# Queries computed with their features on the partitions, in a fused attention and MLP kernel on one core

## The edit

A query tile becomes two heads by 256 tokens, with the weights as the stationary operand, so that features come out on the partitions. The turn on TensorE and its two-sided copy go. The rotary halves lie on different partitions now: VectorE multiplies by sine into `sinq`, two DMAs move its halves into `turned`, and GpSimd adds `turned` to the whole tile. `QT` becomes a ring of six pairs, with the two heads interleaved, and one DMA brings the maxima of both. The row scores get a second bank, `S1B`, that the turned tile had. The first four queries use four banks. Some loads move to ScalarE's queue, a 128x2048 tile is set to zero by GpSimd at the start, and several steps of the lists change places.

```diff
-        QT = pair(attn, "QT", [P, NH, SEQ])
+        QT = pair(attn, "QT", [P, RING, SEQ, 2])
-        Qt = one(attn, "Qt", [P, 2, G4, P])
-        rtmp = one(attn, "rtmp", [P, G4, ROPE])
+        Qt = one(attn, "Qt", [P, LEAD, 2, SEQ])
+        sinq = one(attn, "sinq", [ROPE, LEAD, 2, SEQ])
+        turned = one(attn, "turned", [P, LEAD, 2, SEQ])
...
-        S1, ST0, ST1, Q, QTp, F, U, O = (ps[:, i, :] for i in range(8))
+        S1A, ST0, ST1, Q, S1B, F, U, O = (ps[:, i, :] for i in range(8))
+        ST, S1 = (ST0, ST1), (S1A, S1B)
...
             def query(t, dq, bank=Q):
-                t.need(pe, rope_mul, 8, dq if dq >= LEAD or t.b > 0 else dq - 1)
-                rows, heads = slice(i * P, (i + 1) * P), slice(g * G4, (g + 1) * G4)
-                w1h, w1l, w2s, w2l = (a[:, heads, :].rearrange("p h f -> p (h f)") for a in (*Wq1, Wq2s, Wq2l))
-                f32r_matmul3(pe, bank, ql1[0][:, rows], ql1[1][:, rows], w1h, w1l, True, False)
-                pe.matmul(bank, lhsT=ql2[:, rows], rhs=w2s, start=False, stop=False, skip_group_check=True)
-                pe.matmul(bank, lhsT=ql2[:, rows], rhs=w2l, start=False, stop=True,
-                          skip_group_check=True).then_inc(q_full, 1)
-
-            def turn_query(t, dq):
-                t.need(pe, qtok_done, 8, dq + 1)
-                t.need(pe, qT_lo, 8, dq)
-                for j in range(G4):
-                    last = turn(QTp[:, j * P:(j + 1) * P], Qt[:, dq % 2, j, :])
-                last.then_inc(qt_full, 1)
+                for j in range(2):
+                    h, cols = 2 * idx + j, bank[:, j * SEQ:(j + 1) * SEQ]
+                    f32r_matmul3(pe, cols, Wq1[0][:, h, :], Wq1[1][:, h, :], ql1[0][:], ql1[1][:], True, False)
+                    pe.matmul(cols, lhsT=Wq2s[:, h, :], rhs=ql2[:], start=False, stop=False, skip_group_check=True)
+                    last = pe.matmul(cols, lhsT=Wq2l[:, h, :], rhs=ql2[:], start=False, stop=True, skip_group_check=True)
+                last.then_inc(q_full, 1)
...
             def row_scores(n, i):
-                if 2 * n + i > 0:
-                    pe.wait_ge(max_done, 2 * n + i)
+                if n > 0:
+                    pe.wait_ge(max_done, 2 * n + i - 1)
                 for j in range(2):
-                    last = pe.matmul(S1[:, j * SEQ:(j + 1) * SEQ], lhsT=QT[0][:, 2 * s + j, i * P:(i + 1) * P],
+                    last = pe.matmul(S1[i][:, j * SEQ:(j + 1) * SEQ], lhsT=QT[0][:, slot, i * P:(i + 1) * P, j],
                                      rhs=kT[0][:, b % 2, :], start=True, stop=True)
...
             def q_nope(t, dq, bank=Q):
-                copy(Qt[:, dq % 2, :, 0:KVL], bank.rearrange("p (h f) -> p h f", f=P)[:, :, 0:KVL]) \
-                    .then_inc(qnope_done, 1)
-            def q_turned(t, dq):
-                copy(QT[0][:, g * G4:(g + 1) * G4, i * P:(i + 1) * P], QTp.rearrange("p (h q) -> p h q", q=P)) \
-                    .then_inc(qT_hi, 1)
+                copy(Qt[0:KVL, dq % LEAD, :, :].rearrange("p h q -> p (h q)"), bank[0:KVL, :]).then_inc(qnope_done, 1)
+            def q_split(n):
+                act.wait_ge(qnope_done, n + 1)
+                act.wait_ge(qtok_done, n + 1)
+                copy(QT[0][:, n % RING, :, :].rearrange("p q j -> p j q"), Qt[:, n % LEAD, :, :]).then_inc(qT_hi, 1)
...
             def rope(t, dq, bank=Q):
+                t.need(dve, q_full, 8, dq + 1)
+                t.need(dve, swapped[dq % LEAD], 64, 32 * (dq // LEAD))
+                r = bank[KVL:P, :].rearrange("p (h q) -> p h q", h=2)
+                cos_f, sin_f = (cs_s[KVL:P, a, :].unsqueeze(1).broadcast_to([ROPE, 2, SEQ]) for a in range(2))
+                dve.tensor_tensor(sinq[:, dq % LEAD, :, :], r, sin_f, ALU.mult).then_inc(sin_done, 1)
+                dve.tensor_tensor(Qt[KVL:P, dq % LEAD, :, :], r, cos_f, ALU.mult).then_inc(rope_mul, 1)
+
+            def q_rest(n):
+                dve.wait_ge(qT_hi, n + 1)
+                hi, lo = (a[:, n % RING, :, :].rearrange("p q j -> p j q") for a in QT)
+                minus(lo, Qt[:, n % LEAD, :, :], hi).then_inc(qT_lo, 1)
...
             def rope_sum(t, dq):
                 t.need(pool, rope_mul, 8, dq + 1)
-                dst = Qt[:, dq % 2, :, KVL:P]
-                pool.tensor_tensor(dst, dst, rtmp[:], ALU.add).then_inc(qtok_done, 1)
+                t.need(pool, swapped[dq % LEAD], 64, 32 * (dq // LEAD + 1))
+                t.need(pool, qnope_done, 8, dq + 1)
+                dst = Qt[:, dq % LEAD, :, :]
+                pool.tensor_tensor(dst, dst, turned[:, dq % LEAD, :, :], ALU.add).then_inc(qtok_done, 1)
...
+            pool.memset(turned[:], 0.0).then_inc(turned_zero, 1)
...
             def max_rows(n, i):
-                for j in range(2):
-                    sp.dma_start(QT[0][SPARE:KVL, 2 * s + j, i * P:(i + 1) * P].bitcast(F32),
-                                 negmax[:, n % 2, i, j:j + 1].bitcast(F32)).then_inc(row_set[n % 2], 16)
+                sp.dma_start(QT[0][SPARE:KVL, n % RING, i * P:(i + 1) * P, :].bitcast(F32),
+                             negmax[:, n % 2, i, :].bitcast(F32)).then_inc(row_set[n % 2], 16)
+
+            def swap(n):
+                sp.wait_ge(sin_done, n + 1)
...
+                for a in range(2):
+                    sp.dma_start(turned[P - (a + 1) * ROPE // 2:P - a * ROPE // 2, n % LEAD, :, :],
+                                 sinq[a * ROPE // 2:(a + 1) * ROPE // 2, n % LEAD, :, :]).then_inc(swapped[n % LEAD], 16)
```

More of the change, by code:

```diff
@@ L50 @@
 CT = CHUNK // P
-G4 = 4
 HG = 8
 LEAD = 4
+RING = 6
 LAST = NB * PAIRS
@@ L211, in build @@
         un_done, us_hi, us_lo = sem("un_done"), sem("us_hi"), sem("us_lo")
-        q_full, qt_full, f_full = sem("q_full"), sem("qt_full"), sem("f_full")
+        q_full, f_full = sem("q_full"), sem("f_full")
         qnope_done, rope_mul, qtok_done = sem("qnope_done"), sem("rope_mul"), sem("qtok_done")
         qT_hi, qT_lo = sem("qT_hi"), sem("qT_lo")
+        turned_zero, cs_loaded, sin_done = sem("turned_zero"), sem("cs_loaded"), sem("sin_done")
+        swapped = [sem(f"swapped_{p}") for p in range(LEAD)]
         f_hi, f_lo = sem("f_hi"), sem("f_lo")
@@ L256, in unit_views @@
             w, r = UNITS[u]
-            bank = ps[:, SWB[u % 3], :]
+            bank = ps[:, SWB[u], :]
             if w < 2:
@@ L276, in turn, with keep_warm @@
                 return pe.matmul(dst, lhsT=src, rhs=ident[:], is_transpose=True, start=True, stop=True)
-            def keep_warm(count):
+            def keep_warm(count, bank=S1A):
                 for _ in range(count):
-                    pe.matmul(S1[:, 0:SEQ], lhsT=warm[:, 0:P], rhs=warm[:], start=True, stop=True)
+                    pe.matmul(bank[:, 0:SEQ], lhsT=warm[:, 0:P], rhs=warm[:], start=True, stop=True)
             def join_query(g, part):
@@ L348, in query @@
             def query(t, dq, bank=Q):
[L350 to L351 removed]
+                idx = dq % PAIRS
                 if idx == 0:
@@ L372, in row_scores @@
             def row_scores(n, i):
-                b, s = divmod(n, PAIRS)
-                pe.wait_ge(qT_hi, 8 * b + 2 * (s // 2) + i + 1)
-                if s == 0 and i == 0:
+                b, slot = n // PAIRS, n % RING
+                pe.wait_ge(qT_hi, n + 1)
+                if n % PAIRS == 0 and i == 0:
                     pe.wait_ge(f_lo, 5 * b + 4)
-                if 2 * n + i > 0:
-                    pe.wait_ge(max_done, 2 * n + i)
+                if n > 0:
+                    pe.wait_ge(max_done, 2 * n + i - 1)
@@ L385, in key_scores @@
             def key_scores(n, k):
-                b, s = divmod(n, PAIRS)
-                pe.wait_ge(qT_lo, 8 * b + 2 * (s // 2) + 2)
-                pe.wait_ge(row_set[n % 2], 64 * (n // 2 + 1))
+                b, slot = n // PAIRS, n % RING
+                pe.wait_ge(qT_lo, n + 1)
+                pe.wait_ge(row_set[n % 2], 32 * (n // 2 + 1))
                 if n > 0:
                     pe.wait_ge(exp_done, 2 * n + k - 1)
-                keys, heads = slice(k * P, (k + 1) * P), slice(2 * s, 2 * s + 2)
-                q_hi, q_lo = (a[:, heads, :].rearrange("p h q -> p (h q)") for a in QT)
+                keys = slice(k * P, (k + 1) * P)
+                q_hi, q_lo = (a[:, slot, :, :].rearrange("p q j -> p (q j)") for a in QT)
                 f32r_matmul3(pe, ST[k], kT[0][:, b % 2, keys], kT[1][:, b % 2, keys], q_hi, q_lo, True, True) \
@@ L430, in turn_unit @@
                     pe.wait_ge(rope_mul, LAST)
[L431 to L434, removed]
+                    pe.wait_ge(qnope_done, LAST)
+                elif u == 6:
+                    pe.wait_ge(max_done, 2 * LAST)
+                elif u > 1:
+                    pe.wait_ge(sw_lo, u - 1 if u < 6 else u - 2)
                 for k in range(KT):
@@ L451, in step @@
                     row_scores(n + 1, 0)
+                    row_scores(n + 1, 1)
                 if n + LEAD < LAST:
                     query(t, s + LEAD)
```

(89 more changed lines are left out.)

59 lines of the change are left out of this document (20 added, 39 removed).

## What the kernel has to compute

```python
# x: (8, 256, 256); 16 heads; q and k of a head are 128 + 64 (rotary) wide; kv latent is 64 wide
def attn(h):
    q_latent = _layernorm(h @ q_a_w.T, q_a_ln_w, q_a_ln_b)                 # 192
    q_nope = (q_latent @ q_b_w.T).reshape(B, S, N_HEADS, D_NOPE)
    q_rope = (q_latent @ q_rope_w.T).reshape(B, S, N_HEADS, D_ROPE)
    kv_mixed = h @ kv_a_w.T
    kv_latent, k_rope = (kv_mixed[..., :KV_LORA], kv_mixed[..., KV_LORA:])
    kv_latent = _layernorm(kv_latent, kv_a_ln_w, kv_a_ln_b)
    kv_dec = (kv_latent @ kv_b_w.T).reshape(B, S, N_HEADS, D_NOPE + D_V)
    k_nope, v = (kv_dec[..., :D_NOPE], kv_dec[..., D_NOPE:])
    q_rope = q_rope * cos + _rotate_half(q_rope) * sin                     # k_rope the same
    scores = jnp.einsum('bqhd,bkhd->bhqk', q, k) * scale
    probs = jax.nn.softmax(scores, axis=-1)
    return jnp.einsum('bhqk,bkhd->bqhd', probs, v).reshape(B, S, -1) @ o_w.T

x = x + attn(_layernorm(x))
x = x + ffn(_layernorm(x), ...)      # silu(gate) * up, spline weights, inner width 1024
x = x + conv_block(_layernorm(x), ...)
x = x + ffn(_layernorm(x), ...)
```

## Where the time went without the edit

| | before |
|---|---|
| median of the timed runs | 811.6 us |
| the profiled execution | 812.95 us |
| its span | 811.1 us |
| PE, busy | 758.3 us (93%) |
| DVE, busy | 440.9 us (54%) |
| ACT, busy | 362.1 us (45%) |
| POOL, busy | 236.9 us (29%) |
| DMA packets | 64536, of which 49632 under 512 B |

### Its profile

One profiled execution on the slowest core, in us unless ns is written; L12 is line 12 of the kernel. 1 busy time (PEld: TensorE's weight loads), 2 busy tenths in 40 slices (PEclk: granted clock), 3 DMA queues, 4 the chain that ended last, 5 costly groups with the idle time before them and its releaser, 6 DMA issues.

```text
span 811.1 us, 12763 instructions
## 1 busy us (share of the span) xinstructions
PE 758.3 (93%) x4320; PEld 609.5 (75%) x4320; DVE 440.9 (54%) x1000; ACT 362.1 (45%) x728; POOL 236.9 (29%) x251
## 2 busy tenths in 40 slices
PE   8697989899999999989887899999999999999997
PEld 7464767667676766867655788888788888888886
DVE  3464557557566656656563635455276665445332
ACT  3244656564754746566463523333223333333331
POOL 6724545364554555555251100000000000000000
PEclk9988999999999999999998999999999999999999
DMA  9400131212113131131311120000000000000000
GB/s 286 182 1 15 15 87 28 74 27 67 35 28 77 26 87 28 19 82 29 78 24 47 25 119 1 0 0 1 1 1 2 0 1 1 1 27 26 0 27 26
DMA packets 64536, 32.41 MB, mean 40 GB/s; under 512 B 49632, under 2 KB 57440, under 8 KB 64224
## 3 DMA queue, kind: packets, MB, share of 16 engines
q1 hardware_dynamic: 64336, 31.37, 14.8%
q10 hardware_dynamic: 144, 0.33, 0.1%
HBM read 26.03 MB, written 2.23 MB: 35 GB/s over the span
## 4 chain that ended last, share of the span: by engine, by line
PE 71%; ACT 6%; DVE 6%; DMA 5%; issue 5%; POOL 3%; SPq 3%; DVEq 0%; ACTq 0%; POOLq 0%
PE ps L77 19%; PE ps L78 18%; PE ps L79 18%; PE ps L404 5%; PE ps L276 4%; DMA ctrl_s<-in_ctrl 3%; PE ps L381 3%; ACT E L655 2%; ACT sprod L606 1%; DVE negmax L887 1%; DMA wqb_s<-in_wqb 1%; DMA rB<-rdram 1%; PE ps L362 1%; PE ps L361 1%; PE ps L567 1%
## 5 line engine op out<-in xcount | busy, mean ns | idle before, releaser
L887 DVE TENSOR_REDUCE negmax<-ps 128x2 fp32r<-128x512 f32 x128 | 88.1, 688 | 97.5 <-PE ps L381 95.6
L1043 DVE SCALAR_TENSOR_TENSOR htmp<-ps,silu 128x512 f32<-128x512 f32 x64 | 44.3, 692 | 142.9 <-PE ps L79 133.0
L606 ACT ACTIVATE H_hi<-htmp 128x512 fp32r<-128x512 f32 x80 | 50.6, 632 | 127.5 <-DVE htmp L1043 127.5
L761 ACT ACTIVATE silu<-ps 128x512 f32<-128x512 f32 x80 | 47.9, 598 | 108.6 <-PE ps L79 108.6
L1244 POOL TENSOR_TENSOR mrstd<-mvare,half 128x4 f32<-128x4 f32 x12 | 16.0, 1332 | 268.1 <-DVE mvare L1020 268.0
L381 PE MATMUL ps<-kT_hi,QT_hi 128*128 128x256 f32 x256 | 58.7, 311 | 32.5 <-ACT QT_hi L606 17.6
L381 PEld LDWEIGHTS ps<-kT_hi,QT_hi 128*128 128x128 f32 x256 | 41.3, 193 | 50.2 <-ACT QT_hi L606 25.5
L655 ACT ACTIVATE E<-ps 128x512 f32<-128x512 f32 x128 | 70.9, 593 | 8.9 <-PE ps L79 7.3
L1206 POOL TENSOR_TENSOR rows_s<-rows_s,sprod 128x768 f32<-128x768 f32 x40 | 73.9, 1848 | 3.2 <-ACT sprod L606 2.9
L1157 POOL TENSOR_TENSOR Qt<-Qt,rtmp 128x256 f32<-128x256 f32 x64 | 47.2, 738 | 89.9 <-DVE rtmp L913 89.9
L79 PE MATMUL ps<-Wd_hi,H_lo 128*128 128x256 f32 x256 | 72.4, 283 | 0.0
(11 more groups left out here) (169 smaller groups left out, 1984.9 us busy)
## 6 DMA issues: line engine op xcount, KB each, us to landing
rB<-rdram SPq DMA_DIRECT2D x64, 128.0 KB, 3.0
basis_s<-in_basis SPq DMA_DIRECT2D x8, 768.0 KB, 5.0
QT_hi<-negmax SPq DMA_DIRECT2D x256, 0.5 KB, 2.0
Wn<-rows_s SPq DMA_DIRECT2D x8, 384.0 KB, 3.2
wo_s<-in_wo SPq DMA_DIRECT2D x1, 2048.0 KB, 15.7
out_x<-X SPq DMA_DIRECT2D x4, 512.0 KB, 2.9
wqb_s<-in_wqb SPq DMA_DIRECT2D x2, 768.0 KB, 8.9
X<-in_x SPq DMA_DIRECT2D x1, 1536.0 KB, 19.3
```

Of the source, the lines that this page charges most:

```text
L606: return act.activation(dst, src, ACT.Copy, **kw)
L761: act.activation(silu[:, j % 2, :], mG[:, j % 2, :], ACT.Silu).then_inc(silu_done, 1)
L887: dve.tensor_reduce(negmax[:, n % 2, i, :], S1.rearrange("p (j k) -> p j k", k=SEQ), AX.X, ALU.max, negate=True).then_inc(max_done, 1)
```

## Timing with the edit

The kernel now needs 4.8% more time.

The changed kernel takes 850.8 us (median of 4 runs, 846.7 to 856.4) against 811.8 us for the kernel before: a ratio of 1.0481, with a 95% interval of 1.041 to 1.0551. It is slower by 4.8%. The profiled execution took 856.43 us, with a span of 854.6 us. Every ratio in this document compares executions in the fast state alone: one of 1817.19 us (of the kernel without swap DMAs, lists as changed) and one of 837.62 us (of the kernel with both moves and a small sum) were slow and are in the medians given, but not in the ratios.

What follows compares the result with a forecast made beforehand. Attention was taken as bound by TensorE's ordered list. Turns 28 plus row-score waits 10, less 3 for the query and 6 for the start, gave 29 us or 783 us; predicted 784 us, range 766 to 806.

Steps and rivals of the forecast that it cites:

- The turns take 28 us: On TensorE in attention: four transposes, 0.43 us a step on the chain, go away, saving 28 us over 64 steps.
- The query costs the same: On TensorE: five 512-column matmuls (1.15 us) become ten of 256 (1.2 us), a loss of up to 3 us.
- Half of the row scores' waits, 10 us, come back: In attention: second bank and longer ring lead recover about half of 19.4 us of row-score waits, some 10 us.
- The start takes 6 us more: At the start: the zeroed tile and the first swaps and sums in a row lengthen it, 6 us allowed.
- VectorE's products grow to 0.69 us each, and GpSimd's sum to 1.5: Per attention step: two rotary products grow from 0.41 to about 0.69 us each, GpSimd's sum from 0.74 to about 1.5.
- the swap by DMA has four steps to land in: In attention: the DMA swap of the rotary halves has four steps to land; no cost was counted for it.
- what is added lies mostly beside the path: In attention: added VectorE work (0.56 us a step), GpSimd's doubled sum and the swap lie mostly off the path.
- The way to the other side: Steps end on the in-order VectorE and GpSimd chain, waiting 0.8 us more: 51 us, about 834 us; slower given 0.09.

Runs made afterwards that it cites:

- both moves and a small sum: Changed kernel with Us_lo back in its old place, QT_hi split two pairs ahead instead of three, GpSimd's sum cut from 512 to 16 elements: 829.5 us, ratio 1.0174.

## Review

### Why the prediction was wrong

The forecast was 784 us (766 to 806), faster with a chance of 0.82. The kernel took 850.8 us.

**Main cause.** The halves of the rotary features change places by DMA (the swap), and this DMA is waited for inside in-order lists that have far less lead than the four steps of the query. With two calls put back near their old places in the lists (below), taking out only the swap DMAs and the waits on them moved the kernel from 841.2 us (ratio 1.0385) to 803.5 us (0.9865). That is 5.2 points (hundredths of the time of the kernel before), as much as the whole loss of 4.8%. With the lists as changed, taking out the swap gave 2.2 points (834.3 us, ratio 1.0262). These variants leave out the sine part of the queries.

How the swap acts was read from the trace and not tested apart. VectorE's sine product, 0.57 us of issue by SyncE, 2.00 us until the DMA has landed and 1.28 us of GpSimd's sum form one serial run. In the stretch that was followed, GpSimd waited for it ahead of the spline sums, and ScalarE for those sums ahead of the exponentials. ScalarE's waits for spline sums fell from 39.6 to 19.6 us with the swap out, but TensorE's own waits for exponentials only from 15.8 to 14.7 us, so this path does not carry the whole loss.

**Second cause, and how the two hid each other.** The change also reordered the lists. VectorE makes the low half of the outputs' operand behind its rotary products, so TensorE stood idle 65.0 us for it (4.9 us before), and ScalarE splits a query three pairs ahead instead of two. In the kernel before, moving VectorE's call alone cost 2.3% (831.1 us). In the changed kernel, moving it back alone gave nothing (852.7 us), moving ScalarE's back gave 1.4 points (841.7 us), and both gave no more (841.2 us, 1.0 point). With the swap out, the two orders together were worth 4.0 points (834.3 us against 803.5 us, ratios 1.0262 and 0.9865). So swap and list order each hid the other: either alone gave 1.0 to 2.2 points, both together 6.2. That fits two limits of nearly the same length side by side.

**Point by point.**

- "The turns take 28 us", less up to 3 for the query: right in size, as a net of 25. The kernel with both calls put back, no swap, no sine product and GpSimd's sum cut to 16 elements took 783.7 us, and its matmul engine was busy 27.0 us less than before (731.3 against 758.3), with the changed kernel's 4412 matmuls. That its time is the forecast's 784 us is chance: it leaves out work that the forecast counted in.
- "The query costs the same": right where the granted clock was at its upper level. The 256-column matmuls followed each other every 0.12 us there, ten to a step, and every 0.21 us where it was at the lower one.
- "Half of the row scores' waits, 10 us, come back": right in kind, and too small. Their waits for the query tile and the maxima went from 31.6 us to 2.8 us. In the changed kernel it did not help: TensorE met the next late operand instead. In the kernel of 783.7 us, with the same two banks, its idle time as a whole was 7.0 us less than before (45.8 against 52.8).
- "The start takes 6 us more": too much. The key scores began under 2 us later.
- "VectorE's products grow to 0.69 us each, and GpSimd's sum to 1.5": right in size (0.69 each, and 1.29). What was missed is that the subtraction for the query's low half now reads two inputs from SBUF instead of one from PSUM. It rose from a mean of 684 ns to 848 ns, 10 us in all. Cutting GpSimd's sum to 16 elements took 2.1 points off the kernel with both orders put back (ratios 1.0385 and 1.0174). This run shortened the chain as well as the overlap, so it does not part the two. Nor did this work lie beside the path: with the swap out and both orders back, leaving out the sine product gave 1.3 points (803.5 to 793.7 us) and the small sum another 1.0 (783.7 us).
- **The step that failed** is "the swap by DMA has four steps to land in", with "what is added lies mostly beside the path". The lead of four steps is that of the query's use. In the lists, VectorE makes the sine product of tile n + 4 in step n, GpSimd waits for its swap in the same step, and ScalarE waited for the sum early in step n + 1. So the DMA had at most one step: GpSimd stood idle 108.2 us in 31 waits for it and ScalarE 95.4 us for the sum behind it. The forecast put this wait at nothing in every step; taking the swap out gave 5.2 points with both orders back.
- The way to the other side was named, VectorE and GpSimd in order and a wait of 0.8 us a step for 834 us. It had the direction, and its price was low by 17 us. It was argued from busy shares and no list was followed, the swap was not part of it, and a slower kernel was given only 0.09.

**Where the 43.5 us of span lie.** Idle time of the matmul engine rose from 52.8 us (811.1 less 758.3) to 91.8 us (854.6 less 762.8), 39.0 us more. Its busy time rose by 4.5 us where the turns should have taken off 27.0, so the same matmuls took some 31.5 us longer. The granted clock fits this: 0.88, 0.90 and 0.95 in the three stretches of 100 us between 100 and 400 us, against 1.00 before, and 1.00 again with the swap out and the orders back. Over the whole span it was 0.945 against 0.984, which as an estimate is 34 us of full-speed time more lost (5.5% of 854.6 us less 1.6% of 811.1 us). At a clock of 0.50, behind an idle stretch of 2.12 us, matmuls of 256 columns took 0.21 us instead of 0.12. The forecast had no term for the clock. The Trainium skill, in "TensorE: Matmul & The Clock Gate", section "HAM oscillation — how this bites in real kernels", describes a matmul kernel whose waits for DMAs throttle TensorE again and again, so that each burst starts cold. The traces here agree in that the kernel with the longer waits has the lower clocks, 0.88 to 0.95. They differ in two things: TensorE waited for VectorE's results, and the burst that was followed did not start cold, as its first matmuls took 0.12 us (granted clock 0.97) and only later ones 0.21 us (0.50).

**On the price of the DMA.** A swap DMA of 64 KB landed a median of 2.0 us after its issue. The Trainium skill, in "DMA: Bandwidth & Descriptors", section "Anatomy of one DMA — SWDGE (gpsimd) path", has a fixed cost of about 2.0 us for each DMA, whatever its size, for those issued by GpSimd; these were issued by SyncE, and the number agrees, as does the 2.0 us of the maxima's DMAs of 1.0 KB in the same kernel.

**What stays open.** The run without the swap removes several things at once: the landing, the 1.2 us in which SyncE's queue issues the two DMAs ahead of others, SyncE's wait for the sine product ahead of them (8.1 us between 100 and 420 us with both orders back), and the waits in the lists of VectorE and GpSimd. Which of them weighs most was not tried, nor was GpSimd's wait or the swap's issue put a step later. The other parts of the change (one DMA for two maxima, loads on ScalarE's queue, GpSimd's earlier division of the outputs) were not run alone.

### What to carry to other kernels

Measure the lead of a DMA from the place in each in-order list where it is started to the first place where any engine waits for it, and ask what stands behind that wait. A lead counted to the final use is not enough. Here 4.0 us of swap and sum held spline sums and exponentials that did not need them. Where the largest wait of a profile is removed and the time stays, look for a second limit of the same length, and take both away in one run before either is called harmless.

### What the runs showed of the hardware that was not expected

VectorE and GpSimd hold each other up when both work from SBUF. A VectorE subtraction of 512 elements with two SBUF inputs took 0.69 us in most cases, and 2.12 us in a timeline in which a GpSimd sum ran beside it. Laid over GpSimd's instructions, the 64 subtractions for the query's low half in the changed kernel part in two: 43 ran beside none and took 678 to 700 ns, and 21 ran beside one and took 685 to 1806 ns, with a median of 1226. In the kernel before, 48 of the 64 ran beside a GpSimd instruction, and none took over 693 ns. With the swap out and both orders put back, GpSimd's sum of 512 elements took a median of 1736 ns, against 1287 ns in the changed kernel. By tile, the subtraction for the query's low half, first in the kernel before (one input in PSUM), then in the changed kernel, then with the swap out and both orders back (ns, min/median/max):

```profile
L799 DVE TENSOR_TENSOR QT_lo<-ps,QT_hi x64: 673/681/693, 29.6 to 424.0; 128x512 fp32r<-128x512 f32 x64
```

```profile
L796 DVE TENSOR_TENSOR QT_lo<-Qt,QT_hi x64: 678/690/1806, 38.0 to 472.4; 128x512 fp32r<-128x512 f32 x64
```

```profile
L796 DVE TENSOR_TENSOR QT_lo<-Qt,QT_hi x64: 633/693/4719, 32.5 to 423.6; 128x512 fp32r<-128x512 f32 x64
```

With one input in PSUM no instance went over 693 ns; with two in SBUF one took 4.7 us, beside three GpSimd instructions in a row. The Trainium skill, in "GPSIMD Engine Reference", section "1. Specifications", says that GpSimd's SBUF interfaces are shared with VectorE and contend with instructions that have two SBUF inputs, and the three rows agree.

The second surprise is how much of a loss can be clock. Between the kernel with both orders put back and the same without the swap, the span fell by 34.7 us (837.8 to 803.1). Of these, 22.8 us were busy time of the same 4412 matmuls (759.3 to 736.5), and only 11.9 us were idle time. The granted clocks of all four executions of each agree, 0.960 to 0.968 with the swap and 0.974 to 0.986 without. The sum of idle time does not tell when this happens. Between 100 and 420 us the clock of the changed kernel fell 11 times, each time during or behind an idle stretch of TensorE of 1.9 to 4.0 us, and six more stretches of 1.9 to 3.0 us passed without a fall. In the two kernels whose longest idle stretch there was 1.6 us, the kernel before with the low half of the outputs' operand made late and the one with both orders back and the swap out, it never fell, though they were idle for 65.9 and 66.6 us of their spans. The kernel with both orders back and the swap lies between: its longest was 2.1 us, and the clock fell five times.
